# Two token buffers for three and a hardware loop on GpSimd in an expert layer

## The chip, the cores and the metric

The kernel runs on one NeuronCore of a Trainium2 chip. It is written for the engines directly: TensorE (PE), VectorE (DVE), ScalarE (ACT), GpSimd (POOL) and SyncE (SP) each run their own list of instructions and wait for one another at counting semaphores. The metric is the device time of one execution in microseconds (us); the runs of the kernel before gave 881.08, 878.8 and 878.4, with a median of 878.8.

## What is computed

Images are cut into patches and embedded, text tokens are appended, and an attention layer and a mixture-of-experts layer follow. The change touches the last stage alone. Cut to it, the reference reads:

```
probs = softmax(xn @ router_w.T + router_b)
gates, idx = top_k(probs.T, cap)          # 8 experts, each takes cap = 660 tokens of 5280
xe = xn[idx]                              # gather of the rows of each expert
hmid = gelu(xe @ fc1_w.T + fc1_b)         # 660 x 256 -> 660 x 1024
ye = hmid @ fc2_w.T + fc2_b               # 660 x 1024 -> 660 x 256
out = zeros(T, h).at[idx].add(ye * gates) # scatter, added to the rows of each token
out = out / gate_sums
```

The gates are divided by their sums before the scatter, and the scatter adds to the rows of `out`, which hold the attention's result already.

## The kernel before

Everything up to the routing (the span's first 600 us) is untouched. The expert stage works on one expert after the other, each with NA = 6 tiles of A = 110 tokens. Float32 products are made of three products of high and low parts, so each engine has parts to split: ACT writes gelu twice (`hT_hi`, and `h_raw`, one of four buffers), DVE subtracts to `hT_lo` (line 1533).

**TensorE**, for expert e (lines 1115 to 1131): `fc1` groups 0 and 1, `output_rows(e-1, 3..5)`, `slot_values(e+1)` (48 small matmuls which find the token of each slot of the next expert), `fc1` groups 2 to 15, then `fc2` in four quarters with the transposes of the next expert's gathered rows between them. A group of `fc1` is six matmuls of 330 columns. Group n waits for `h_ready` 16e+n-3 (line 1066): DVE must have made `hT_lo` of group n-4 of this expert, for group n writes its bank of PSUM again. So TensorE can be four groups ahead of DVE and no more.

**VectorE**, for expert e from 1 on (`expert`, lines 1549 to 1576): `hidden(e, 0)`, `weigh(e-1, 3..5)`, `hidden(e, 1)`, `tokens(e+1)`, `hidden(e, 2..7)`, and then work for the next expert. `hidden(e, f)` makes `hT_lo` of groups 2f and 2f+1 and splits a piece of W2. `weigh` multiplies rows of the output by their gate into `yw` (line 1511) and counts `y_ready`. `tokens(e+1)` (lines 1486 to 1502) copies what `slot_values(e+1)` left in PSUM and makes of it the token numbers `tok` and the gates `wslot` of expert e+1, with five short instructions.

**GpSimd** issues the indirect DMAs (lines 563 to 590), written out for all experts: `gather(e)` brings the six tiles of expert e from `xn_rows` in DRAM into `xe`, and `scatter(e-1)` adds the six tiles of `yw` to `out`, each as soon as `y_ready` counts it. Both read `tok`. Each scatter tile counts `scattered` by 16 when its data has landed, so 96 per expert.

The tables `slotv`, `tokf`, `tok` and `wslot` have NTB = 3 buffers, and expert e uses number e % 3. `tokens(e)` writes the buffer that expert e-3 used, and therefore waits until the scatters of experts 0 to e-3 have landed (lines 1490 and 1491).

SyncE loads the weights of the experts in a hardware loop (line 432), whose waits compare with register values.

Of the kernel before, what the change touches and what calls it, by code (L numbers as in the profile page):

```python
# [18 lines left out]
D = 256  # L19
# [8 lines left out]
NE, FF = 8, 1024  # L28
# [12 lines left out]
A = 110  # L41
NA = CAP // A
# [2 lines left out]
TPE = NK * SEG  # L45
NV = 5
HALF = CAP // 2
NTB = 3
STEPS, DIGIT, NCAND, ONACT = 10, 8, 7, 3
HALF_STEPS = STEPS // 2  # L50
TOP = 2.0 ** 16
# [74 lines left out]
def build(nc, xT, wl, h0, addrows, clsrows, minus, watt, vecs, rowv, w1, w2, const_f, const_b, out):  # L126
    ctx = ExitStack()
    with ctx:
        def sb(name, shape, dt=F32):
            return ctx.enter_context(nc.sbuf_tensor(name, shape, dt))  # L130

        def sem(name):
            return ctx.enter_context(nc.semaphore(name))
# [38 lines left out]
        def cut(arena, *shape, dt=F32):  # L172
            n = int(np.prod(shape))
            words = n if dt == F32 else n // 2
            v = arena[:, at[0]:at[0] + words]
            at[0] += words
            assert at[0] <= arena.shape[1], at[0]
            if dt != F32:
                v = v.bitcast(dt)
            if len(shape) > 1:  # L180
                names = "abcde"[:len(shape)]
                v = v.rearrange(f"p ({' '.join(names)}) -> p {' '.join(names)}", **dict(zip(names, shape)))
            return v
# [3 lines left out]
        W2 = cut(H, 2, KFF, D)  # L187

        R_ARENA = sb("r_arena", [128, 8576])  # L190
        at[0] = 0
        xT_s = cut(R_ARENA, KF, B * NP)
        wl_s = cut(R_ARENA, KF, D)
        at[0] = 0
        PT = cut(R_ARENA, 4, 4, T)
        yT = cut(R_ARENA, 2, KD, PAIR)
        rS = cut(R_ARENA, KD, T)
        xc = cut(R_ARENA, RT, D)
        xn2 = cut(R_ARENA, 2, RT, D)
        xn2T = cut(R_ARENA, KD, PAIR)  # L200
        at[0] = 0
        yw = cut(R_ARENA, NA, D)
# [15 lines left out]
        SGN = cut(R_ARENA, ONACT, SEGT)  # L218
        at[0] = 4 * 4 * T + 2 * KD * PAIR + KD * T + 3 * RT * D + KD * PAIR
        VAL = cut(R_ARENA, NCOL, NV + 1, dt=BF16)  # L220
        slotv = cut(R_ARENA, NTB, NV, NA)
        tokf = cut(R_ARENA, NTB, NA)
        tok_w = cut(R_ARENA, NTB, NA)
        tok = tok_w.bitcast(I32)
        wslot = cut(R_ARENA, NTB, NA)

        with ExitStack() as early:
# [34 lines left out]
        def bank(i):  # L263
            return ps_all[:, i, :]
# [45 lines left out]
        scattered = sem("scattered")  # L310
# [8 lines left out]
        def apart(eng):  # L319

            eng.sem_inc(passed[eng], 1)
# [117 lines left out]
        def _(pool):  # L439
# [70 lines left out]
            for b in ROUNDS:  # L510
                n, u = divmod(b, 2)
# [48 lines left out]
                    .then_inc(w2_split, 1)  # L560
            pool.wait_ge(warm_in, 16)

            def gather(e):
                pool.wait_ge(tok_ready, e + 1)
                apart(pool)
                for a in range(NA):
                    pool.indirect_dma_start(xe[0:A, a, :], None, xn_rows,  # L567
                                            bass.IndirectOffsetOnAxis(tok[0:A, e % NTB, a:a + 1], 0),
                                            bounds_check=NTOK - 1).then_inc(gathered[a // 3], 16)

            rows_out = out.rearrange("b t d -> (b t) d")

            def scatter(e):
                for a in range(NA):
                    pool.wait_ge(y_ready, NA * e + a + 1)
                    apart(pool)
                    if e > 0 and a == 0:
                        pool.wait_ge(scattered, 16 * NA * e)
                        apart(pool)
                    pool.indirect_dma_start(rows_out, bass.IndirectOffsetOnAxis(tok[0:A, e % NTB, a:a + 1], 0),  # L580
                                            yw[0:A, a, :], None, bounds_check=NTOK - 1,
                                            compute_op=ALU.add).then_inc(scattered, 16)

            gather(0)
            for e in range(1, NE):
                pool.wait_ge(xet_done, 4 * e)
                apart(pool)
                gather(e)
                scatter(e - 1)
            scatter(NE - 1)  # L590

        @block.scalar
# [542 lines left out]
        def _(dve):  # L1136
# [303 lines left out]
            def one_hot_places(e, parts=range(NK)):  # L1440
                iota = kb("iota")[0:A, :].rearrange("p (o a) -> p o a", o=1).to_broadcast([A, SEG, A])
                if e == 1:
                    dve.wait_ge(idxw_done, 1)
                for k in parts:
                    place = b_t[0:A, k * SEG:(k + 1) * SEG].rearrange("p (s o) -> p s o", o=1)\
                        .to_broadcast([A, SEG, A])
                    dve.tensor_tensor(ONEB[0:A, k * SEG:(k + 1) * SEG, :], place, iota, ALU.is_equal)\  # L1447
                       .then_inc(oh_ready, 1)
# [34 lines left out]
                   .then_inc(wslot0_ready, 1)  # L1483
                dve.wait_ge(wslot0_ready, 1)

            def tokens(e):
                u = e % NTB

                dve.wait_ge(idx_done, e + 1)
                if e >= NTB:  # L1490
                    dve.wait_ge(scattered, 16 * NA * (e - NTB + 1))
                dve.tensor_copy(slotv[0:A, u].rearrange("p v a -> p (v a)"), bank(6)[0:A, 0:NV * NA])\
                   .then_inc(tok_chain, 1)
                dve.wait_ge(tok_chain, 4 * e + 1)
                dve.scalar_tensor_tensor(tokf[0:A, u, :], slotv[0:A, u, 1, :], float(A), slotv[0:A, u, 0, :],
                                         ALU.mult, ALU.add).then_inc(tok_chain, 1)
                dve.tensor_tensor(wslot[0:A, u, :], slotv[0:A, u, 2, :], slotv[0:A, u, 3, :], ALU.add)\
                   .then_inc(tok_chain, 1)
                dve.wait_ge(tok_chain, 4 * e + 3)
                dve.tensor_tensor(wslot[0:A, u, :], wslot[0:A, u, :], slotv[0:A, u, 4, :], ALU.add)\  # L1500
                   .then_inc(tok_chain, 1)
                dve.tensor_copy(tok[0:A, u, :], tokf[0:A, u, :]).then_inc(tok_ready, 1)

            def weigh(e, tiles):

                for a in tiles:
                    at_bank, at_col = ((0, 0), (0, D), (1, 0), (4, 0), (4, D), (5, 0))[a]
                    dve.wait_ge(yt_done, NA * e + (2, 2, 3, 5, 5, 6)[a])
                    if e > 0 and a == 0:
                        dve.wait_ge(scattered, 16 * NA * e)  # L1510
                    dve.tensor_scalar(yw[0:A, a, :], bank(at_bank)[0:A, at_col:at_col + D], wslot[0:A, e % NTB, a:a + 1],  # L1511
                                      None, ALU.mult).then_inc(y_ready, 1)

            def low_W1(e, u, parts=range(KD)):
# [13 lines left out]
            def low_hidden(e, parts):  # L1528
                for n in parts:
                    f, j = hidden_order(e)[n]  # L1530
                    cols = slice(j * HALF, (j + 1) * HALF)
                    dve.wait_ge(gelu_done, 32 * e + 2 * n + 2)
                    dve.tensor_tensor(hT_lo[:, f, cols], h_raw[:, n % 4, :], hT_hi[:, f, cols].bitcast(F32),  # L1533
                                      ALU.subtract).then_inc(h_ready, 1)
# [11 lines left out]
                    dve.tensor_tensor(W2_lo[:, f, :], W2[:, u, f, :], W2_hi[:, f, :].bitcast(F32), ALU.subtract)\  # L1546
                       .then_inc(w2_split, 1)

            def expert(e, u, seen, more):

                v = 1 - u
                if e == 0:
                    one_hot_places(1, range(0, 1))
                    low_hidden(0, range(0, 2))
                    one_hot_places(1, range(1, 2))
                    low_hidden(0, range(2, 5))
                    one_hot_places(1, range(2, 3))
                    low_hidden(0, range(5, 2 * SV_AT_FIRST + 2))
                    tokens(1)
                    low_hidden(0, range(2 * SV_AT_FIRST + 2, 2 * KFF))  # L1560
                else:
                    hidden(e, u, seen, range(0, 1))
                    weigh(e - 1, range(3, NA))
                    hidden(e, u, seen, range(1, SV_AT + 1))
                    tokens(e + 1)
                    hidden(e, u, seen, range(SV_AT + 1, KFF))
                low_W1(e + 1, v)
                if more:
                    one_hot_values(e + 2)
                low_xeT(e + 1, range(0, 2))  # L1570
                if more:
                    one_hot_places(e + 2, range(0, 1))
                weigh(e, range(0, 3))
                low_xeT(e + 1, range(2, 4))
                if more:
                    one_hot_places(e + 2, range(1, NK))
# [11 lines left out]
            low_xeT(0, range(2, 4))  # L1588
            first_slot_weights()
            for e in range(NE - 1):  # L1590
                expert(e, e % 2, 16 * (e // 2) + 16, e + 2 < NE)
            hidden(NE - 1, 1, 8 * NE, range(0, 1))
            weigh(NE - 2, range(3, NA))
            hidden(NE - 1, 1, 8 * NE, range(1, KFF))
            dve.wait_ge(tok_chain, 4 * NE)
            weigh(NE - 1, range(NA))

# [48 lines left out]
```

## Time and profile before

| what | value |
|---|---|
| runs, us | 881.08, 878.8, 878.4 (median 878.8) |
| the profiled execution, us | 881.08 |
| its span, us | 879.2 |
| TensorE busy | 744.7 us, 85% |
| VectorE busy | 608.1 us, 69% |
| ScalarE busy | 353.0 us, 40% |
| GpSimd busy | 366.7 us, 42% |
| mean granted clock of TensorE | 0.926 of full speed |

The span is what the profile covers; the execution's own time lies 1.9 us above it. Shares of busy time are means over stages with different limits, so the expert stage (from about 592 us to the end) has to be read by itself. Busy times of neighbouring instructions on one engine overlap a little, as each is counted from its start to its end and the next begins before that. A busy time of TensorE says nothing of its clock, which is given apart: 1.00 is 2.4 GHz and 0.50 is 1.2 GHz.

### The profile page before, as it was taken

To read this page: it belongs to the slowest core of one execution; us is meant where nothing else is said; L and a number is where in the kernel's file an instruction comes from. 1 tells how busy PE (TensorE), PEld (TensorE's weight loads), DVE (VectorE), ACT (ScalarE), POOL (GpSimd) and SP (SyncE) were. 2 spreads that over 40 slices of the span, in tenths; PEclk is the share of its full clock that TensorE was granted. 3 is DMA by queue.
4 is the path that set the end of the run, shared out by engine and by line. 5 is a ranking of instruction groups with operands and counts; after the bars stand their busy time and mean duration, and the time that the engine had idled before them with its cause. 6 is when DMAs were issued, how large, how long until landed. Compare 5 with 4: busy or idle time off the path is not lost. (4 is left out here: it accounts for less than half of the span.)

```text
span 879.2 us, 18596 instructions
## 1 busy us (share of the span) xinstructions
PE 744.7 (85%) x6840; PEld 672.5 (76%) x6840; DVE 608.1 (69%) x1439; ACT 353.0 (40%) x761; POOL 366.7 (42%) x440
## 2 busy tenths in 40 slices
PE   3899999999999999999999621158999999999994
PEld 2678787778877788777887421158999999999994
DVE  1326778787787787877866558767887877877551
ACT  0203434343343433434333125306376475574570
POOL 3113354353553534535344233131556355364444
PEclk8889999999999999999999755559999999999998
DMA  9963575565755657446464171110353453443122
GB/s 290 279 91 61 72 118 91 82 97 88 117 97 89 89 84 119 100 95 82 86 104 75 31 226 48 48 32 7 90 142 43 128 124 60 129 86 47 36 32 32
DMA packets 80685, 82.35 MB, mean 94 GB/s; under 512 B 36161, under 2 KB 74943, under 8 KB 80244
## 3 DMA queue, kind: packets, MB, share of 16 engines
q1 hardware_dynamic: 67980, 66.92, 38.5%
q0 software_dynamic: 11584, 10.96, 8.0%
q10 hardware_dynamic: 1032, 3.30, 1.1%
q8 instruction: 55, 0.90, 0.5%
q14 instruction: 34, 0.28, 0.1%
HBM read 34.59 MB, written 16.22 MB: 58 GB/s over the span
## 5 line engine op out<-in xcount | busy, mean ns | idle before, releaser
L580 POOL DMA_INDIRECT out<-r_arena x48 | 81.3, 1694 | 116.2 <-DVE r_arena L1511 105.8
L641 ACT ACTIVATE r_arena<-ps_all 126x660 f32<-126x660 f32 x128 | 92.3, 721 | 85.0 <-PE ps_all L843 84.8
L505 POOL TENSOR_SCALAR_AFFINE_SELECT r_arena<-r_arena 126x660 f32<-126x660 f32 x128 | 97.6, 768 | 55.5 <-ACT r_arena L641 55.5
L1226 DVE RECIPROCAL r_arena<-ps_all 128x165 f32<-128x165 f32 x64 | 76.1, 1189 | 55.2 <-PE ps_all L858 55.2
L1215 DVE TENSOR_REDUCE mx<-ps_all 128x4 f32<-128x504 f32 (+1 forms) x160 | 104.5, 667 | 12.7 <-PE ps_all L820 11.0
L820 PE MATMUL ps_all<-Kp,Qp 96*65 96x56 f32 (+1 forms) x512 | 91.6, 295 | 0.0
L1533 DVE TENSOR_TENSOR hT_lo<-r_arena,hT_hi 128x330 fp32r<-128x330 f32 x128 | 63.2, 502 | 38.9 <-ACT r_arena L724 38.9
L843 PE MATMUL ps_all<-Qp,Kp 98*126 98x166 f32 x512 | 83.8, 286 | 4.1 <-ACT r_arena L641 2.7
L567 POOL DMA_INDIRECT xe<-xn_rows,r_arena x48 | 60.4, 1257 | 62.1 <-issue 36.5
L1075 PE MATMUL ps_all<-xeT_hi,W_hi 128*128 128x330 f32 x256 | 81.9, 320 | 2.0 <-DVE hT_lo L1533 2.0
L1095 PE MATMUL ps_all<-hT_hi,W_hi 128*128 128x330 f32 x256 | 81.6, 319 | 0.0
L1075 PE MATMUL ps_all<-xeT_lo,W_hi 128*128 128x330 f32 x256 | 81.4, 318 | 0.0
L722 ACT ACTIVATE hT_hi<-ps_all,vec_s 128x330 fp32r<-128x330 f32 x128 | 68.9, 538 | 30.6 <-PE ps_all L1075 29.8
L1075 PE MATMUL ps_all<-xeT_hi,W_lo 128*128 128x330 f32 x256 | 80.7, 315 | 0.0
L1095 PE MATMUL ps_all<-hT_hi,W_lo 128*128 128x330 f32 x256 | 80.5, 314 | 0.0
L1095 PE MATMUL ps_all<-hT_lo,W_hi 128*128 128x330 f32 x256 | 80.4, 314 | 0.0
L619 ACT ACTIVATE q_hi<-ps_all,vec_s 128x166 fp32r<-128x166 f32 x64 | 22.1, 396 | 131.2 <-PE ps_all L781 131.2
L843 PEld LDWEIGHTS ps_all<-Qp,Kp 98*126 98x126 f32 x512 | 68.6, 189 | 7.6 <-ACT r_arena L641 3.7
L820 PEld LDWEIGHTS ps_all<-Kp,Qp 96*65 96x65 f32 (+1 forms) x512 | 67.9, 169 | 5.6
L817 PE MATMUL ps_all<-cb 128*128 128x392 bf16 (+1 forms) x160 | 55.3, 345 | 17.2 <-DVE mx L1215 15.5
L724 ACT ACTIVATE r_arena<-ps_all,vec_s 128x330 f32<-128x330 f32 x128 | 67.9, 531 | 0.0
L858 PE MATMUL ps_all<-r_arena,V 126*32 126x165 f32 x1024 | 61.9, 315 | 1.0 <-POOL r_arena L505 1.0
(174 smaller groups left out, 1694.3 us busy)
## 6 DMA issues: line engine op xcount, KB each, us to landing
H<-w SPq DMA_DIRECT2D x16, 1024.0 KB, 5.6
Qp<-q_hi SPq DMA_DIRECT2D x64, 166.0 KB, 3.9
Kp<-k_hi SPq DMA_DIRECT2D x128, 63.0 KB, 4.1
Qp<-q_lo SPq DMA_DIRECT2D x32, 166.0 KB, 4.7
out<-H SPq DMA_DIRECT2D x16, 330.0 KB
xn_rows<-r_arena SPq DMA_DIRECT2D x16, 330.0 KB
Kp<-k_lo SPq DMA_DIRECT2D x64, 63.0 KB, 4.1
H<-h SPq DMA_DIRECT2D x1, 3360.0 KB, 23.9
```

The lines of the kernel that those rows point to most:

```text
L505: pool.affine_select(PT[0:S, g, :, :], PT[0:S, g, :, :], [[0, 4], [STEP - 1, T]], ALU.is_ge, 0.0, base=STEP - 2, channel_multiplier=-STEP) ...
L580: pool.indirect_dma_start(rows_out, bass.IndirectOffsetOnAxis(tok[0:A, e % NTB, a:a + 1], 0), yw[0:A, a, :], None, bounds_check=NTOK - 1, ...
L641: act.activation(PT[0:S, g, :, :].rearrange("p (k h) t -> p k h t", k=2), pair[:, :, :, 0:T], ACT.Exp, scale=float(HD) ** -0.5).then_inc(e ...
L722: act.activation(hT_hi[:, f, j * HALF:(j + 1) * HALF], bank(n % 4)[:, 0:HALF], ACT.Gelu, bias=b1_s[:, e, f:f + 1]).then_inc(gelu_done, 1)
L724: act.activation(h_raw[:, n % 4, :], bank(n % 4)[:, 0:HALF], ACT.Gelu, bias=b1_s[:, e, f:f + 1]).then_inc(gelu_done, 1)
L820: mm = pe.matmul(dst[0:rows, 2 * j * cols:2 * (j + 1) * cols].rearrange("p (w s) -> p w s", w=2), Qp[0:MROW, q, h, at_row:at_row + rows], ...
L843: mm = pe.matmul(dst[0:S, j * TE:(j + 1) * TE], Kp[0:MROW + 2, q, h, g % 2, :], Qp[0:MROW + 2, q, h, :], start=(j == 0), stop=(j == 1), sk ...
L1075: mm = pe.matmul(bank(n % 4)[:, 0:HALF], w[:, k, f * 128:(f + 1) * 128], x[:, k, cols], start=(i == 0), stop=(i == len(terms) - 1))
L1095: mm = pe.matmul(bank(4 + c)[:, 0:HALF], w[:, f, c * 128:(c + 1) * 128], h[:, f, cols], start=(i == 0), stop=(i == len(terms) - 1))
L1215: dve.tensor_reduce(dst, src, AX.X, ALU.max).then_inc(max_ready, 1)
L1226: dve.reciprocal(rS[:, c, :], bank(2 + c)[:, T:2 * T]).then_inc(rs_sum, 1)
L1533: dve.tensor_tensor(hT_lo[:, f, cols], h_raw[:, n % 4, :], hT_hi[:, f, cols].bitcast(F32), ALU.subtract).then_inc(h_ready, 1)
```

## The change

```
-NTB = 3
...
-        slotv = cut(R_ARENA, NTB, NV, NA)
+        slotv = cut(R_ARENA, 2, NV, NA)
...
-            gather(0)
-            for e in range(1, NE):
+            def regather(e, u):
                 pool.wait_ge(xet_done, 4 * e)
                 apart(pool)
-                gather(e)
-                scatter(e - 1)
-            scatter(NE - 1)
+                gather(e, u)
+
+            gather(0, 0)
+            regather(1, 1)
+            scatter(0, 0, False)
+            with pool.Fori(0, NE // 2 - 1) as it:
+                regather(2 * it + 2, 0)
+                scatter(2 * it + 1, 1, True)
+                regather(2 * it + 3, 1)
+                scatter(2 * it + 2, 0, True)
+            scatter(NE - 1, 1, True)
...
-            def tokens(e):
-                u = e % NTB
+            def tokens(e, u, again):
 
                 dve.wait_ge(idx_done, e + 1)
-                if e >= NTB:
-                    dve.wait_ge(scattered, 16 * NA * (e - NTB + 1))
+                if again:
+                    dve.wait_ge(scattered, 16 * NA * (e - 1))
...
                 else:
                     hidden(e, u, seen, range(0, 1))
-                    weigh(e - 1, range(3, NA))
+                    weigh(e - 1, v, range(3, NA), e > 1)
                     hidden(e, u, seen, range(1, SV_AT + 1))
-                    tokens(e + 1)
+                    tokens(e + 1, v, again)
                     hidden(e, u, seen, range(SV_AT + 1, KFF))
```

VectorE, expert 1, around `tokens(2)`; L1511 is `weigh`, L1533 `hT_lo`, L1492 the first instruction of `tokens`. Before:

```order
L1511 TENSOR_SCALAR r_arena<-ps_all,r_arena 110x256 [waits yt_done] x3
L1543 CAST W_hi<-H 128x256
L1533 TENSOR_TENSOR hT_lo<-r_arena,hT_hi 128x330 [waits gelu_done] x2
L1546 TENSOR_TENSOR W_lo<-H,W_hi 128x256 [waits w2_hi_ready]
L1492 COPY r_arena<-ps_all 110x30 [waits idx_done]
L1495 SCALAR_TENSOR_TENSOR r_arena<-r_arena 110x6 [waits tok_chain]
```

And now, where the lines have moved down by five:

```order
L1516 TENSOR_SCALAR r_arena<-ps_all,r_arena 110x256 [waits yt_done] x3
L1548 CAST W_hi<-H 128x256
L1538 TENSOR_TENSOR hT_lo<-r_arena,hT_hi 128x330 [waits gelu_done] x2
L1551 TENSOR_TENSOR W_lo<-H,W_hi 128x256 [waits w2_hi_ready]
L1497 COPY r_arena<-ps_all 110x30 [waits scattered,idx_done]
L1500 SCALAR_TENSOR_TENSOR r_arena<-r_arena 110x6 [waits tok_chain]
```

Nothing has moved on VectorE; the copy waits for `scattered` besides.

GpSimd, the gather of expert 2 and the scatter of expert 1 behind it (L567 is the gather's DMA, L580 the scatter's). Before:

```order
L567 DMA xe<-xn_rows,r_arena 110x256 [waits xet_done,tok_ready]
L567 DMA xe<-xn_rows,r_arena 110x256 x5
L580 DMA out<-r_arena 5280x256 [waits y_ready,scattered]
L580 DMA out<-r_arena 5280x256 [waits y_ready] x5
L567 DMA xe<-xn_rows,r_arena 110x256 [waits xet_done,tok_ready]
```

And now, with the head of the loop's body (L566 and L579 are the two DMAs):

```order
L563 REGISTER_ALU [waits xet_done]
L566 DMA xe<-xn_rows,r_arena 110x256 [waits tok_ready]
L566 DMA xe<-xn_rows,r_arena 110x256 x5
L574 ISA
L577 REGISTER_ALU [waits y_ready]
L579 DMA out<-r_arena 5280x256 [waits scattered]
L574 REGISTER_ALU
L579 DMA out<-r_arena 5280x256 [waits y_ready]
L574 REGISTER_ALU
L579 DMA out<-r_arena 5280x256 [waits y_ready]
```

The DMAs stand in the same order; each scatter tile has one register instruction ahead of it.

## Rows read from the trace of the kernel before

**Rows 1.** The page: TensorE's slices of the span (22 us each) and granted clock.

```profile
PE   3899999999999999999999621158999999999994
...
PEclk8889999999999999999999755559999999999998
```

**Rows 2.** Expert periods: length, busy us per engine, clock, DMA share, GB/s.

```profile
670.00:704.00 34.00, 34.00 (x264) 33.95 (x262) 27.50 (x62) 20.25 (x42) 17.72 (x12) 1.00 0.43 102
```

**Rows 3.** VectorE's timeline around `tokens(3)`: start, us, engine, line.

```profile
668.98 1.26 DVE L1511 TENSOR_SCALAR r_arena<-ps_all,r_arena 110x256 f32<-110x256 f32 x3
...
673.97 0.18 DVE L1492 COPY r_arena<-ps_all 110x30 f32<-110x30 f32 x1
...
674.84 0.91 DVE L1533 TENSOR_TENSOR hT_lo<-r_arena,hT_hi 128x330 fp32r<-128x330 f32 x2
```

**Rows 4.** GpSimd's timeline in the same stretch.

```profile
670.41 1.57 POOL L580 DMA_INDIRECT out<-r_arena  x1 [2.06 <-DVE r_arena L1511]
...
674.18 1.58 POOL L580 DMA_INDIRECT out<-r_arena  x1 [0.30 <-issue]
676.06 1.64 POOL L567 DMA_INDIRECT xe<-xn_rows,r_arena  x1 [0.30 <-issue]
...
684.13 1.09 POOL L567 DMA_INDIRECT xe<-xn_rows,r_arena  x1 [0.30 <-issue]
```

**Rows 5.** Line 580 over the whole span: the landing of the scatters.

```profile
DMA to landing us min/median/max: 4.0/4.2/6.2
```

**Rows 6.** GpSimd's timeline: the last scatter of all.

```profile
874.24 1.57 POOL L580 DMA_INDIRECT out<-r_arena  x1 [0.30 <-issue]
```

**Rows 7.** Windows of half a microsecond: the last one in which data moves.

```profile
877.50:878.00 0.50, 0.00 (x0) 0.00 (x0) 0.00 (x0) 0.00 (x0) 0.00 (x0) 0.50 0.30 43
```

**Rows 8.** TensorE's timeline where `fc1` group 8 begins (its first weights at 675.39).

```profile
675.39 0.19 PEld L1075 LDWEIGHTS ps_all<-xeT_hi,W_hi 128*128 128x128 f32 x1
675.52 0.32 PE L1075 MATMUL ps_all<-xeT_hi,W_hi 128*128 128x330 f32 x1
```

**Rows 9.** Timeline of the first expert: TensorE waits for `hT_lo` and goes on.

```profile
598.54 0.91 DVE L1533 TENSOR_TENSOR hT_lo<-r_arena,hT_hi 128x330 fp32r<-128x330 f32 x2
...
599.09 0.42 PE L1075 MATMUL ps_all<-xeT_hi,W_hi 128*128 128x330 f32 x1 [1.38 <-DVE hT_lo L1533]
```

**Rows 10.** The registers' instructions at the head of SyncE's loop, line 432.

```profile
L432 SPq FUSED_REGOPS  x3: 64/65/73, 515.1 to 720.0; - x3
```

**Rows 11.** Windows where TensorE's clock (third number from the end) falls or rises.

```profile
12.00:13.00 1.00, 0.47 (x3) 0.05 (x1) 0.42 (x1) 0.00 (x0) 0.00 (x0) 1.00 0.97 347
14.00:15.00 1.00, 0.00 (x0) 0.00 (x0) 0.00 (x0) 0.00 (x0) 0.00 (x0) 0.94 1.05 387
28.00:29.00 1.00, 0.00 (x0) 0.00 (x0) 0.00 (x0) 0.99 (x2) 0.00 (x0) 0.77 0.92 218
29.00:30.00 1.00, 0.29 (x1) 0.32 (x2) 0.00 (x0) 0.45 (x2) 0.35 (x2) 0.50 1.76 406
35.00:36.00 1.00, 1.00 (x5) 0.80 (x4) 1.00 (x4) 0.00 (x0) 0.00 (x0) 0.82 0.77 215
504.00:506.00 2.00, 0.11 (x1) 0.00 (x0) 1.71 (x7) 0.00 (x0) 0.00 (x0) 1.00 0.18 42
506.00:508.00 2.00, 0.00 (x0) 0.00 (x0) 0.54 (x3) 0.00 (x0) 1.04 (x2) 0.60 0.45 131
594.00:596.00 2.00, 2.00 (x11) 2.00 (x11) 2.00 (x6) 0.96 (x2) 0.00 (x0) 0.71 0.00 0
```

**Rows 12.** TensorE's timeline: the first `fc1` matmuls, at half clock.

```profile
592.73 0.62 PE L1075 MATMUL ps_all<-xeT_hi,W_hi 128*128 128x330 f32 x1
...
593.15 0.48 PE L1075 MATMUL ps_all<-xeT_lo,W_hi 128*128 128x330 f32 x1
...
594.80 0.48 PE L1075 MATMUL ps_all<-xeT_lo,W_hi 128*128 128x330 f32 x1
```

**Rows 13.** The chain of waits: a quarter of `fc2` at full clock.

```profile
798.30 3.64 PE ps_all L1095 x24
```

More of the change, by code:

```diff
@@ L187, in build @@
         W2 = cut(H, 2, KFF, D)
-        R_ARENA = sb("r_arena", [128, 8576])
+        R_ARENA = sb("r_arena", [128, 8520])
         at[0] = 0
@@ L220, in build @@
         VAL = cut(R_ARENA, NCOL, NV + 1, dt=BF16)
-        slotv = cut(R_ARENA, NTB, NV, NA)
-        tokf = cut(R_ARENA, NTB, NA)
-        tok_w = cut(R_ARENA, NTB, NA)
+        slotv = cut(R_ARENA, 2, NV, NA)
+        tokf = cut(R_ARENA, 2, NA)
+        tok_w = cut(R_ARENA, 2, NA)
         tok = tok_w.bitcast(I32)
-        wslot = cut(R_ARENA, NTB, NA)
+        wslot = cut(R_ARENA, 2, NA)
         with ExitStack() as early:
@@ L561, in _, with gather @@
             pool.wait_ge(warm_in, 16)
-            def gather(e):
+            def gather(e, u):
                 pool.wait_ge(tok_ready, e + 1)
@@ L567, in gather, with scatter @@
                     pool.indirect_dma_start(xe[0:A, a, :], None, xn_rows,
-                                            bass.IndirectOffsetOnAxis(tok[0:A, e % NTB, a:a + 1], 0),
+                                            bass.IndirectOffsetOnAxis(tok[0:A, u, a:a + 1], 0),
                                             bounds_check=NTOK - 1).then_inc(gathered[a // 3], 16)
             rows_out = out.rearrange("b t d -> (b t) d")
-            def scatter(e):
+            def scatter(e, u, again):
                 for a in range(NA):
@@ L576, in scatter @@
                     apart(pool)
-                    if e > 0 and a == 0:
+                    if again and a == 0:
                         pool.wait_ge(scattered, 16 * NA * e)
                         apart(pool)
-                    pool.indirect_dma_start(rows_out, bass.IndirectOffsetOnAxis(tok[0:A, e % NTB, a:a + 1], 0),
+                    pool.indirect_dma_start(rows_out, bass.IndirectOffsetOnAxis(tok[0:A, u, a:a + 1], 0),
                                             yw[0:A, a, :], None, bounds_check=NTOK - 1,
                                             compute_op=ALU.add).then_inc(scattered, 16)
-            gather(0)
-            for e in range(1, NE):
+            def regather(e, u):
                 pool.wait_ge(xet_done, 4 * e)
                 apart(pool)
-                gather(e)
-                scatter(e - 1)
-            scatter(NE - 1)
+                gather(e, u)
[8 more added lines that the diff above has]
+            scatter(NE - 1, 1, True)
         @block.scalar
@@ L1502, in tokens, with weigh @@
                 dve.tensor_copy(tok[0:A, u, :], tokf[0:A, u, :]).then_inc(tok_ready, 1)
-            def weigh(e, tiles):
+            def weigh(e, u, tiles, again):
                 for a in tiles:
@@ L1508, in weigh @@
                     dve.wait_ge(yt_done, NA * e + (2, 2, 3, 5, 5, 6)[a])
-                    if e > 0 and a == 0:
+                    if again and a == 0:
                         dve.wait_ge(scattered, 16 * NA * e)
-                    dve.tensor_scalar(yw[0:A, a, :], bank(at_bank)[0:A, at_col:at_col + D], wslot[0:A, e % NTB, a:a + 1],
+                    dve.tensor_scalar(yw[0:A, a, :], bank(at_bank)[0:A, at_col:at_col + D], wslot[0:A, u, a:a + 1],
                                       None, ALU.mult).then_inc(y_ready, 1)
@@ L1547, in hidden, with expert @@
                        .then_inc(w2_split, 1)
-            def expert(e, u, seen, more):
+            def expert(e, u, seen, more, again):
                 v = 1 - u
@@ L1558, in expert @@
                     low_hidden(0, range(5, 2 * SV_AT_FIRST + 2))
-                    tokens(1)
+                    tokens(1, 1, again)
                     low_hidden(0, range(2 * SV_AT_FIRST + 2, 2 * KFF))
@@ L1572, in expert @@
                     one_hot_places(e + 2, range(0, 1))
-                weigh(e, range(0, 3))
+                weigh(e, u, range(0, 3), again)
                 low_xeT(e + 1, range(2, 4))
@@ L1590, in _ @@
             for e in range(NE - 1):
-                expert(e, e % 2, 16 * (e // 2) + 16, e + 2 < NE)
+                expert(e, e % 2, 16 * (e // 2) + 16, e + 2 < NE, e > 0)
             hidden(NE - 1, 1, 8 * NE, range(0, 1))
-            weigh(NE - 2, range(3, NA))
+            weigh(NE - 2, 0, range(3, NA), True)
             hidden(NE - 1, 1, 8 * NE, range(1, KFF))
             dve.wait_ge(tok_chain, 4 * NE)
-            weigh(NE - 1, range(NA))
+            weigh(NE - 1, 1, range(NA), True)
 def kernel(**inputs):
```

## The prediction

> **What bounds the kernel now.** I read the page first, for the slices of the span: TensorE is busy to nine tenths or more from about 592 us nearly to the end, at full clock in the last third [rows 1]. Then the windows over one expert's period: in 34 us TensorE is busy for all 34.00, VectorE for 27.5, GpSimd for 17.7 [rows 2]; the other periods from 636 to 806 read the same. So the expert stage is TensorE's, without a gap. What another engine does there costs nothing until TensorE runs out of work, and then it costs in full. Last I read the timelines of VectorE, GpSimd and TensorE around one call of `tokens`, as the change puts a wait there.
>
> **The new wait.** `tokens(3)` begins at 673.97 [rows 3]. From now on it needs all six scatters of expert 1. The last three of them can't start before `weigh` at 668.98 has made their tiles [rows 3]; GpSimd issues them at 670.41, 672.29 and 674.18 [rows 4]. So the last one is issued 0.21 us after VectorE arrives; in all six periods that distance is 0.19 to 0.21. A scatter lands 4.2 us (4.0 to 6.2) after its issue [rows 5]. Counted from the instruction's start: the very last one starts at 874.24, its data moves until just before 878.0, and the span ends at 879.2 [rows 6, 7], which leaves no room for 4.2 us counted from its end, 875.8. The copy thus starts no earlier than 674.18 + 4.2 = 678.4 where it started at 673.97: VectorE loses 0.21 + 4.2 = 4.4 us. Add 0.1 for what lies between the landing and the copy and for the loop (below): 4.5 us. The bounds are 4.2 (landing in 4.0) and 6.4 (landing in 6.2); I stay at the median, since nothing else loads the queues there.
>
> **Who waits behind it.** On VectorE, all of `hidden(e, 2..7)` stands behind `tokens`. `hT_lo` of group 4 begins at 674.84 in the trace before [rows 3], and TensorE's group 8 needs it. That group's first weights load at 675.39 and its first matmul starts at 675.52 [rows 8]. How long TensorE takes to go on once `hT_lo` is there is seen in the first expert: it starts 0.55 us after the start of the DVE instruction (598.54 to 599.09) [rows 9]. 674.84 + 0.55 is 675.39, exactly when the weights loaded. TensorE's lead of four groups is thus used up to within 0.13 us today, and a restart costs about as much, since weights are no longer loaded ahead. The delay of VectorE becomes TensorE's delay one for one: **4.5 us per expert, 6 experts, 27 us**. Below nothing I don't go: the only thing taken away is a wait of the old `tokens` that was long met.
>
> **What comes after, in each period.** VectorE has less to do per pair of groups than TensorE and catches up; its next inputs come from TensorE and ScalarE and shift with them. On GpSimd, the gather of the next expert stands behind the scatter and waits for `tokens`: it began at 676.06 [rows 4] and will begin at about 678.4 + 0.8 (the five instructions lie between 673.97 and 674.84 [rows 3]) + 0.9 (as from the end of the first tile of `weigh` to the first scatter) = 680.1, 4.0 us later, while those who need its rows are 4.5 later. Its last DMA would be issued at 684.13 + 4.0 = 688 and land a few us on, and the transposes that read it stand behind three quarters of `fc2`, past 695 as things are now. No cost. SyncE's weight loads wait for VectorE's splits and shift with all else.
>
> **The loop on GpSimd.** Each scatter tile of experts 1 to 6 has one register instruction more. Its price on GpSimd isn't in the trace. On SyncE such an instruction takes 0.065 us [rows 10]; the whole 0.30 us ahead of a scatter [rows 4] holds a wait, the counting by `apart` and the issue, so one more step should stay below 0.3, and not below zero. Two of them lie between the tile that `weigh` releases and the last: 0 to 0.6 us per expert, in five of the six periods (`scatter(0)` is outside the loop). I take the 0.1 added above, by SyncE's row, and keep the other end: up to 2.5 us more in all. The jump back lies between a scatter and a gather that must now wait 3.9 us for `tokens` anyway, which hides it. The shorter program takes nothing off TensorE's list, so it gains nothing. The smaller arena moves addresses only.
>
> **TensorE's clock.** Here is a second cost. In the expert stage the clock is 1.00 [rows 2]. Elsewhere it falls to 0.50 when TensorE lacks work: near 15 us the last matmul ends at 12.5 and the clock falls at 14.9; at 504.1 the last matmul ends and it falls at 506.4; at 28.5 it falls in a microsecond without any matmul [rows 11]. (These are points inside the windows, worked out from their mean clock: 0.60 over 506 to 508 is 0.4 us at 1.00 and 1.6 at 0.50.) The wait of 1.38 us in the first expert was survived [rows 9]. Waits of 2.3 to 2.4 us were enough for a fall; 4.5 us is longer, and I expect a fall **in each of the six**. The Trainium skill's page "TensorE: Matmul & The Clock Gate", section "HAM oscillation — how this bites in real kernels", tells of the same pattern, matmuls in bursts between waits for DMA with a fall in every pass; by it the sum is the one with the clock in it, and without it the 27 us alone, which is the first rival below.
>
> What a fall costs: the clock stays low after TensorE has gone on. It was low from 28.5 to 35.4, 6.8 us, though work came back at 29.7; in the first expert, with `fc1` from 592.7 on, it was back at 595.2, 2.5 us later [rows 11, 12]. If it falls 2.3 us or somewhat more into the wait of 4.5 and stays low for 6.8, TensorE works at half clock for 4.6 us or, with a fall 3.4 us into the wait, for 5.7; the shortest case is 2.5. I take 4.9, since a fall with a restart 1 to 2 us behind it is most like the case at 28.5. At half clock `fc1` starts a matmul each (594.80 - 593.15)/6 = 0.275 us [rows 12], at full clock one takes 3.64/24 = 0.152 [rows 13]: 45% of the low time is lost. 4.9 x 0.45 = 2.2 us per expert, six times: **13 us** (bounds: 2.5 x 0.45 x 6 = 7 and 5.7 x 0.45 x 6 = 15).
>
> **The sum.** 27 + 13 = 40 us. On the profiled execution that is a span of 879 + 40 = 919 and a time of 921; it was the slowest of three, 2.3 us above the median, and the prediction is made on the median: 878.8 + 40 = **919**.
>
> **The rivals.**
>
> 1. *The clock holds.* TensorE waits but keeps its clock, in all or most of the six. For: the waits before that it survived, though none was over 1.4 us with dense work around it. Against: three falls after 2 to 3 us. Time: 878.8 + 27 = 906, to 911 with a fall in two of six.
> 2. *GpSimd's loop is slow.* Register instructions, waits with register values or the start of a pass delay the scatters by 1 us or more in each expert, and every bit of it is VectorE's wait. For: no row shows them on GpSimd. Against: SyncE's loop. With 1 to 3 us in five or six periods: 925 to 937. A landing of 6.2 instead of 4.2 gives 12 us more, 931, by the same path.
> 3. *Not slower.* The wait is met before VectorE arrives, so `tokens` starts as before and TensorE sees nothing: 879. That needs the last scatter issued 4.2 us earlier, at 669.8 where it was at 674.18; it decides at the point where the six scatters have landed by 674.0. `weigh` at 668.98 allows the first of the last three at 670.4 at best, so this fails unless the count of `scattered` doesn't mean what I read in the code. Then the loop alone is left, within 0.3%.
> 4. *Half of it is given back.* TensorE's four groups of lead are worth more than I read, or the stage after the stall has slack: each expert pays 2 to 3 us without a fall of the clock, 12 to 18 us in all, 891 to 897. The rows of the windows, 34.00 of 34.00, speak against it.
>
> **How the numbers follow.** My forecast (both costs, 912 to 926) has 0.66; rival 1 (903 to 912) 0.14; rival 2 (926 to 940) 0.11; rival 3 0.04; rival 4 0.05. The range reaches to the case without the clock, 905, and into rival 2, 929: left out are rivals 3 and 4 and most of rival 2, under 0.2. A measurement of this kernel tells 0.3% (2.6 us) from no change. Slower by more than that: 0.66 + 0.14 + 0.11 + 0.05 less a little, 0.95; within it 0.04; faster 0.01, as no step of the change takes anything off the path.
>
> **What would show it.** In the profile after, the copy of `tokens` (now line 1497) should be preceded by an idle time of 4.2 to 4.7 us that ends with the scatter, six times; TensorE should wait six times 4 to 5 us for `hT_lo` (now line 1538), always at group 8 of `fc1`; the clock should fall in each and the period from one `tokens` to the next grow from 34.2 to about 41 us. GpSimd's scatters should stand 1.9 us apart as before; 2.2 or more speaks for rival 2. The span up to 636 us should not change. I am wrong if TensorE waits elsewhere, or if its clock stays at 1.00 in the periods.

## The result and the profile after

The changed kernel takes 918.03 us (median of 4 runs, 917.41 to 920.11); the kernel before, beside it, 878.6. The ratio is 1.0455, with a 95% interval of 1.0418 to 1.0492: 39.4 us slower. The interval leaves some 3 us on either side of that. The profiled execution of the kernel after has a span of 916.1 us and took 917.84.

The page of the kernel after: busy time by engine, TensorE's slices and its clock.

```profile
PE 758.9 (83%) x6840; PEld 685.4 (75%) x6840; DVE 609.1 (66%) x1439; ACT 354.0 (39%) x761; POOL 374.2 (41%) x440
...
PE   4898999999999999999996213588989898988994
...
PEclk8899999999999999999997555599989898989897
```

The nines of [rows 1] are broken by eights, and so is the clock: five of the six periods show as an eight, and the first, with its shorter fall (below), still rounds to a nine. VectorE's busy time is what it was (609.1 to 608.1), so the loss is waiting. TensorE has the same 6840 matmuls but 14 us more of busy time, as matmuls at half clock last longer (below).

The waits of the kernel after, from 600 us on: engine, line, what it waited for, us in total, times, the longest.

```profile
PEld ps_all L1081 <- DVE hT_lo L1538: 26.1, 6, 4.5
DVE r_arena L1497 <- DMA out<-r_arena: 25.8, 6, 4.4
PE ps_all L1081 <- DVE hT_lo L1538: 24.5, 6, 4.2
```

VectorE waits for the scatters in front of the copy of `tokens`, six times, 25.8 us; TensorE then waits for `hT_lo`, six times, 24.5 us. Before, from 600 us on, there is no row of the first kind, as the copy follows its neighbour without a gap, and TensorE waits for `hT_lo` once, for 0.6 us in the first expert:

```profile
PE ps_all L1075 <- DVE hT_lo L1533: 0.6, 1, 0.6
```

VectorE's timeline in expert 2, which answers to [rows 3]:

```profile
677.04 0.42 DVE L1551 TENSOR_TENSOR W_lo<-H,W_hi 128x256 fp32r<-128x256 f32 x1
681.76 0.19 DVE L1497 COPY r_arena<-ps_all 110x30 f32<-110x30 f32 x1 [4.30 <-DMA out<-r_arena]
...
682.61 0.91 DVE L1538 TENSOR_TENSOR hT_lo<-r_arena,hT_hi 128x330 fp32r<-128x330 f32 x2
```

GpSimd's timeline there, as [rows 4]:

```profile
673.82 1.57 POOL L579 DMA_INDIRECT out<-r_arena  x1 [2.08 <-DVE r_arena L1516]
675.70 1.58 POOL L579 DMA_INDIRECT out<-r_arena  x1 [0.30 <-issue]
677.59 1.58 POOL L579 DMA_INDIRECT out<-r_arena  x1 [0.30 <-issue]
683.48 2.94 POOL L566 DMA_INDIRECT xe<-xn_rows,r_arena  x1 [4.32 <-DVE r_arena L1507]
```

The last scatter starts at 677.59, the copy at 681.76: 4.17 us, the landing of [rows 5]. The scatters stand 1.88 us apart, in the loop as before in the written-out list. The first tile of the gather behind the wait keeps GpSimd for 2.94 us where it was 1.64 [rows 4], for a reason that no run here shows; TensorE doesn't wait for the gathered rows in this kernel.

TensorE's timeline: the last matmul of `fc1` group 7, and the first of group 8, which answers to [rows 8]:

```profile
678.76 0.31 PE L1081 MATMUL ps_all<-xeT_hi,W_lo 128*128 128x330 f32 x1
683.16 0.64 PE L1081 MATMUL ps_all<-xeT_hi,W_hi 128*128 128x330 f32 x1 [4.08 <-DVE hT_lo L1538]
683.60 0.48 PE L1081 MATMUL ps_all<-xeT_lo,W_hi 128*128 128x330 f32 x1
```

From start to start it is 4.40 us where 0.15 is the pace: the delay is 4.25 us. Over the six gaps (4.36, 4.40, 4.32, 4.40, 4.52, 4.37) it is 26.4 - 0.9 = 25.5 us. The matmuls behind the gap last 0.48 us instead of 0.31, as those at half clock do in [rows 12].

Windows of 2 us of the kernel after, around two of the six falls (clock: third number from the end):

```profile
642.00:644.00 2.00, 1.03 (x6) 1.03 (x7) 1.97 (x9) 0.00 (x0) 0.70 (x1) 0.94 0.02 4
646.00:648.00 2.00, 2.00 (x12) 2.00 (x11) 0.85 (x4) 1.26 (x3) 1.39 (x3) 0.71 0.20 56
680.00:682.00 2.00, 0.00 (x0) 0.00 (x0) 0.21 (x2) 0.25 (x1) 0.00 (x0) 0.82 0.40 51
688.00:690.00 2.00, 2.00 (x14) 2.00 (x14) 1.47 (x4) 1.42 (x4) 1.51 (x2) 0.97 0.21 56
```

In the first period the clock falls at 643.8, after TensorE has gone on, and is back at 647.2: 3.4 us of work at 1.2 GHz. In the second it falls at 681.3, within the wait, and is back at 688.1, 4.9 us behind the restart. The other four are like the second, with 5.2 to 5.3 us of work at half clock. Together 29.3 us, of which 45% is lost (a matmul starts each 0.275 us instead of 0.152): 13.2 us.

25.5 + 13.2 = 38.7 us of the 39.4 measured. The spans themselves differ by 36.9 only, as this execution reached the first copy of `tokens` at 608.2 and the one of before at 610.7, in a part that the change doesn't touch:

```profile
L1492 DVE COPY r_arena<-ps_all x7: 181/182/183, 610.7 to 810.7; 110x30 f32<-110x30 f32 x7
L1497 DVE COPY r_arena<-ps_all x7: 184/189/190, 608.2 to 845.2; 110x30 f32<-110x30 f32 x7
```

From there to the end it is 307.9 to 268.5, again 39.4.

### The profile page after: what moved, and what is told of

It reads as the page before. It is cut to its first block and busy times, and to the rows that moved or that the text cites. A ratio compares the mean times of both kernels' runs of the same rounds, so it can differ in the third digit from the quotient of the medians.

```text
span 916.1 us, 18658 instructions
## 1 busy us (share of the span) xinstructions
PE 758.9 (83%) x6840; PEld 685.4 (75%) x6840; DVE 609.1 (66%) x1439; ACT 354.0 (39%) x761; POOL 374.2 (41%) x440
## 5 line engine op out<-in xcount | busy, mean ns | idle before, releaser
L579 POOL DMA_INDIRECT out<-r_arena x48 | 79.9, 1664 | 124.1 <-DVE r_arena L1516 113.7
L1081 PE MATMUL ps_all<-xeT_hi,W_hi 128*128 128x330 f32 x256 | 88.6, 346 | 26.6 <-DVE hT_lo L1538 26.6
L566 POOL DMA_INDIRECT xe<-xn_rows,r_arena x48 | 69.2, 1443 | 86.2 <-DVE r_arena L1507 51.5
L1081 PE MATMUL ps_all<-xeT_lo,W_hi 128*128 128x330 f32 x256 | 86.8, 339 | 0.0
L1081 PE MATMUL ps_all<-xeT_hi,W_lo 128*128 128x330 f32 x256 | 86.2, 337 | 0.0
L1081 PEld LDWEIGHTS ps_all<-xeT_hi,W_hi 128*128 128x128 f32 x256 | 54.2, 212 | 28.7 <-DVE hT_lo L1538 28.7
```

The source lines that it names most:

```text
L566: pool.indirect_dma_start(xe[0:A, a, :], None, xn_rows, bass.IndirectOffsetOnAxis(tok[0:A, u, a:a + 1], 0), bounds_check=NTOK - 1).then_in ...
L1081: mm = pe.matmul(bank(n % 4)[:, 0:HALF], w[:, k, f * 128:(f + 1) * 128], x[:, k, cols], start=(i == 0), stop=(i == len(terms) - 1))
```

## The experiments

Three theories were to be told apart: that the wait itself (25.5 us) and the clock behind it (13.2 us) make the loss; that the loop on GpSimd carries a part; and that the clock is a by-product which costs little. Ratios are to the kernel before, in the same rounds.

**The wait without the loop.** The kernel before with two buffers:

```
-NTB = 3
+NTB = 2
```

> The kernel before with NTB = 2 and nothing else: GpSimd's list stays written out, so only the wait of tokens on the scatters is new. My theory (the wait and the clock that falls behind it make all of the loss, the loop costs nothing): the time of the changed kernel, 916 to 920 us, ratio to before 1.042 to 1.049; VectorE idle six times 4.3 us before the copy of tokens; TensorE's clock falls in all six periods. Rival (the loop on GpSimd carries a part of the loss): clearly under 916, by what the register instructions and jumps cost.

Measured: 918.91 us, ratio 1.0473 (1.0438 to 1.0508). Its waits, from 600 us on:

```profile
DVE r_arena L1492 <- DMA out<-r_arena: 25.9, 6, 4.5
PE ps_all L1075 <- DVE hT_lo L1533: 24.6, 6, 4.3
```

The clock falls in all six periods here too. The whole loss is there without a loop, within the 3 us of the interval.

**The loop without the wait.** Three buffers; GpSimd's loop of two passes with three experts each:

```
+            with pool.Fori(0, 2) as it:
+                for j in range(3):
+                    regather(3 * it + 2 + j, (2 + j) % 3)
+                    scatter(3 * it + 1 + j, (1 + j) % 3, True)
```

> The loop alone: three buffers as before, GpSimd's loop of two passes with three experts each, so that each buffer number is a constant; waits with register values and one register instruction per scatter as in the changed kernel, but tokens waits one expert less, as before. My theory: as the kernel before, 879 us, within 0.3%; no fall of the clock in the periods. Rival (the loop costs time on GpSimd): the scatters stand over 1.9 us apart, or the gathers start later; 882 to 895 us.

Measured: 878.46 us, ratio 0.9999 (0.997 to 1.0028). The loop costs nothing that can be measured, with some 2.5 us of doubt. It is not the very loop of the change (two passes for three), but its waits and its register instruction per scatter are the same. The rows of the changed kernel say why: per line, the registers' instructions on GpSimd with their ns (min/median/max) and the first and last start.

```profile
L574 POOLq ALU_OP  x30: 32/32/35, 665.6 to 878.7; - x30
...
L591 POOLq COMPARE_BRANCH  x3: 40/53/53, 715.9 to 879.5; - x3
```

A register instruction takes 32 ns and a compare with its jump 53, and the DMAs still stand 0.30 us apart.

**The wait with TensorE kept at work.** The changed kernel, with matmuls that nobody reads between groups 7 and 8 of `fc1`:

```
+                if 1 <= e < NE - 1:
+                    fc1(e, range(split, 8))
+                    for i in range(28):
+                        pe.matmul(bank(7)[:, 0:HALF], W1_hi[:, 0, 0:128], xeT_hi[:, 0, 0:HALF], start=True, stop=True)
+                    fc1(e, range(8, 2 * KFF))
```

> The changed kernel with 28 matmuls on TensorE that nobody reads (330 columns each, into a bank of PSUM that is free there), between group 7 and group 8 of fc1 of experts 1 to 6: 28 x 0.152 = 4.3 us, as long as TensorE waits there. The wait is as long as before but TensorE isn't idle. My theory: the clock stays at 1.00 and its share of the loss is gone: 918 - 13 = 905 us (903 to 908). Rival (the clock's share is small, the wait makes all of the 39 us): 916 to 920 us, for the filler hides in the wait.

Measured: 903.2 us, ratio 1.0312 (1.0276 to 1.0348). VectorE still waits 25.8 us for the scatters, but TensorE is never idle. The window over the period after 681 us, of the changed kernel and then of this one:

```profile
681.00:722.00 41.00, 36.70 (x264) 36.38 (x264) 27.82 (x61) 20.38 (x42) 19.13 (x12) 0.92 0.37 85
```

```profile
681.00:722.00 41.00, 41.00 (x310) 40.82 (x309) 29.79 (x67) 22.74 (x49) 21.07 (x14) 1.00 0.38 88
```

With 168 matmuls more the kernel is 14.8 us faster than the changed one (918.03 to 903.2), and 15.7 faster than the kernel with two static buffers, which ran in the same rounds (918.91); its clock stays at 1.00 in all six periods. That is the clock's share, measured by itself, to some 3 us, so it agrees with the 13.2 of the trace. Over the kernel before of these rounds (878.23) 25.0 us remain, as the medians have it (24 to 31 by the ratio), for the wait of 25.5.

**Half of the filler.** 14 matmuls instead of 28, so that TensorE idles for the last 2.0 us only.

> As with 28 matmuls that nobody reads, but 14 (2.1 us) ahead of group 8: TensorE works for half of the wait and idles for the other 2.1 us. The delay by the wait is the same 4.25 us per expert. If the clock holds, 903 us as with 28; if it falls in each, 915. By the waits seen so far (1.4 us survived, 2.3 not) I expect it to hold in most periods: 903 to 908.

Measured: 912.36 us, ratio 1.037 (1.0305 to 1.0436), more than I expected. TensorE idled for 1.96 to 2.11 us, and the clock fell in four of the six periods. Windows around the second of them:

```profile
686.00:688.00 2.00, 2.00 (x12) 2.00 (x13) 2.00 (x7) 0.72 (x2) 1.78 (x1) 0.83 0.00 0
690.00:692.00 2.00, 2.00 (x13) 2.00 (x12) 1.18 (x4) 1.42 (x4) 1.67 (x2) 0.81 0.35 104
```

TensorE had gone on at 685.9, after 2.06 us of idling, and worked at 1.00 for 1.4 us more before the clock fell at 687.3, to come back at 690.8. Four such falls of 3.4 us cost 6.1 us, and the wait 25.5: 910.0 over 878.4, where the interval is 905 to 917. A wait of 2 us is thus not safe here. Nor does the length alone decide: the clock fell behind the wait of 1.96 and held behind one of 2.06. What decides is open.

**`tokens` earlier and later.** Where VectorE's call of `tokens` stands sets how long it waits:

```
-                    hidden(e, u, seen, range(1, SV_AT + 1))
+                    hidden(e, u, seen, range(1, TOK_AT + 1))
                     tokens(e + 1, v, again)
-                    hidden(e, u, seen, range(SV_AT + 1, KFF))
+                    hidden(e, u, seen, range(TOK_AT + 1, KFF))
```

The changed kernel has it behind `hidden` 1. With TOK_AT = 0:

> The other way: tokens right behind weigh, ahead of hidden 1. VectorE waits from about 670.2 to 678.3 on the scale of the trace before, 8.1 us; TensorE needs group 2's hT_lo for group 6 at 673.7 and gets it at about 679.8: 6.1 us per expert, 37 us in all. The clock falls in each, 2 to 3.4 us into the wait, so less of the low stretch is left for work than with 4.25 us: 1.5 to 2 us per expert, 9 to 12 in all. Sum 46 to 49: 924 to 927 us. If the clock's cost were the same as before it would be 929, without it 915.

With TOK_AT = 2:

> Tokens behind hidden 2: VectorE waits 3.0 us instead of 4.3, TensorE 2.3 to 2.5 us at group 10 instead of 4.25: 15 us in six periods. If the clock falls in each as in the changed kernel, 2 us more per period: 905 us. If it holds for a wait of this length: 894 us. I expect falls in most of them, as waits of 2.3 to 2.4 us were enough in the trace before: 898 to 906.

With TOK_AT = 3:

> Tokens behind hidden 3: VectorE arrives at about 677.1 on the scale of the trace before, and waits until 678.4, 1.3 us. TensorE needs group 8's hT_lo (behind hidden 4) for group 12 at 679.2 and gets it at 679.8: 0.6 us per expert, and the clock holds. The gather is 3.4 us later against TensorE than before, a little beside the weight loads: up to 0.5 us more. Sum 6 x (0.6 to 1.1) = 4 to 7 us: 882 to 886 us. Rival (tokens' place matters only by the scatter wait): 4 us, 882 us.

With TOK_AT = 4:

> The changed kernel with tokens(e+1) on VectorE three steps of hidden later (behind hidden 4 instead of behind hidden 1); TensorE's slot_values stay where they are. VectorE arrives 3 x 1.83 = 5.5 us later less its 0.7 us of tokens, at about 4.9 us behind the old place, when the scatters have landed (4.2 to 4.4 us behind it). My theory: no wait, no fall of the clock, 879 us within 0.5%; the gather starts 1 us later than in the changed kernel, which nobody sees. Rival (the gather's lateness matters, or the two buffers cost something else): 885 us or more, with TensorE waiting at the transposes of the next expert.

| `tokens` behind | VectorE waits in all, us | TensorE idle for `hT_lo`, us | clock falls, of six periods | time, us | ratio, interval |
|---|---|---|---|---|---|
| `weigh` (0) | 48.6 | 37.5 | six | 930.53 | 1.0558, 1.0497 to 1.0618 |
| `hidden` 1 (the change) | 25.8 | 24.5 | six | 918.03 | 1.0455, 1.0418 to 1.0492 |
| `hidden` 2 | 17.0 | 15.7 | four | 902.65 | 1.0261, 1.0206 to 1.0316 |
| `hidden` 3 | 4.9 | 3.7 | none | 884.36 | 1.0062, 1.0031 to 1.0093 |
| `hidden` 4 | none | none | none | 887.65 | 1.0126, 1.0097 to 1.0155 |

(At 0, some 2 us of TensorE's idling lie outside the six gaps, which sum to 35.4.) The first four rows follow the sum, each over the kernel before of its rounds. At 0 the six gaps are 5.8 to 6.0 us of idling and 36.3 us of delay, and 26.2 us of work at half clock cost 12: 927, where 930.5 was measured, with an interval of 922 to 933. The falls came 2.0 to 5.1 us into the wait, more scattered than the 2 to 3.4 that I expected. At 2, 16.7 us of delay and 16 us at half clock, 7 us: 902 for 902.7. Its third wait is 3.4 us since one scatter landed late (3.6 us of waiting at VectorE); of the other five, 2.3 to 2.7 us, the clock held behind one of 2.26 and one of 2.41 and fell behind one of 2.27. At 3, 3.7 us for `hT_lo` and 1.9 for gathered rows, the first sign of what the next row shows: 884 for 884.4, slower by 0.3 to 0.9%.

```profile
PE ps_all L1060 <- DMA xe<-xn_rows,r_arena: 1.9, 2, 1.4
```

One thing stands outside the six periods. In the traces at 2, 3 and 4 and with half of the filler, the clock is low for 3.4 us in the first expert as well, from the end of `slot_values` with its 48 small matmuls on (600.6 to 604.0 in the trace at 3), with waits of TensorE of under 1 us ahead of it; the traces of the kernel before and of the changed one have no such fall. It costs 1.5 us where it comes. So a fall doesn't need a wait of 2 us either.

The last row is a miss. The wait is gone, yet 9 us remain (9.4 by the medians, 8.5 to 13.6 by the ratio). The half-clock stretch in the first expert can be 1.5 us of that. Its waits on TensorE make 6.9:

```profile
PE ps_all L1060 <- DMA xe<-xn_rows,r_arena: 6.9, 5, 1.6
```

It waits for the gathered rows of the next expert. The gather's place and SyncE's weight loads, in the timelines of GpSimd and SyncE, and the transpose that waits on TensorE:

```profile
684.59 1.09 POOL L566 DMA_INDIRECT xe<-xn_rows,r_arena  x1 [0.30 <-issue]
...
684.64 0.38 SPq L429 DMA_DIRECT2D H<-w  x1
687.22 0.37 SPq L426 DMA_DIRECT2D H<-w  x1
...
690.92 0.79 PE L1060 MATMUL ps_all<-cf,xe 110*128 110x110 f32 x6 [1.16 <-DMA xe<-xn_rows,r_arena]
```

The third tile is issued at 684.59 and TensorE goes on at 690.92, 6.3 us later, while the median landing of this line is 3.2 in the kernel before (at most 6.7) and 3.9 here. Two loads of 1 MB run beside it, and from 687 to 690 the DMA engines are at a share of 1.03 to 1.10:

```profile
687.00:688.00 1.00, 1.00 (x9) 1.00 (x8) 0.97 (x4) 0.00 (x0) 0.94 (x1) 1.00 1.03 355
```

**The same with the loads held.** One wait more on SyncE ahead of each load of W2:

```
                 sp.wait_ge(w2_split, KFF * e - KFF)
                 apart(sp)
+                sp.wait_ge(gathered[1], 48 * e)
+                apart(sp)
```

> The kernel with tokens behind hidden 4 (887.7 us, no wait on VectorE, but TensorE waits 1.2 to 1.6 us per expert for the gathered rows), and one wait more on SyncE: each load of W2 holds until the gather of the next expert has landed, so that the two loads of 1 MB no longer run beside it. My theory (the gather, 4.6 us later than before, has come to lie beside the weight loads, and its third tile lands after 6.3 us instead of 3.2): TensorE's waits for the gather go, 879 to 881 us. Rival (the gather is simply issued too late): 886 to 889 us, as its third tile is issued at the same time.

Measured: 877.13 us, ratio 0.9983 (0.9953 to 1.0012). The third tile of that gather is issued as late as it was, the loads of weights start behind the gather, and TensorE's wait is gone. The third tile, the two loads, and what is left ahead of the line of transposes (1062 here):

```profile
685.37 1.09 POOL L568 DMA_INDIRECT xe<-xn_rows,r_arena  x1 [0.30 <-issue]
693.71 0.37 SPq L431 DMA_DIRECT2D H<-w  x1
694.46 0.37 SPq L426 DMA_DIRECT2D H<-w  x1
```

```profile
  issue: 0.9, 1
  DVE xeT_lo L1532: 0.6, 1
```

So it was the weight loads beside the gather, not its late issue alone. This version has two buffers and GpSimd's loop and takes the time of the kernel before; it is 41 us faster than the changed kernel, and no faster than the one before beyond the noise.

**A control.** The kernel before with the held loads alone.

> The kernel before with nothing but the held loads of W2: a control for the version with tokens behind hidden 4. If holding the loads gains nothing by itself, this is 878 us within 0.3%, and the two buffers and the loop cost nothing there. If it gains 1 to 3 us by itself, that version has hidden a loss of the same size.

Measured: 877.69 us, ratio 0.9989 (0.9969 to 1.001). Holding the loads gains nothing that can be told from noise, so it doesn't hide a loss of the two buffers.

## Why the prediction was right, and where it was off

**The bound.** TensorE was the bound of the stage and had no slack: VectorE's waits of 4.3 us each came out as 4.25 us of TensorE's and in the time.

**The new wait.** Predicted 4.5 us per expert, measured 4.3 on VectorE and 4.25 on TensorE: 25.5 us for 27. The 0.1 us that I added for the wake-up and the loop wasn't there (4.17 us from the scatter's start to the copy, no more than the median landing), and the landing was to be counted from the instruction's start, as the end of the span had said [rows 6, 7]. TensorE waited at group 8, at the place that the lead of four groups gives.

**The loop.** Predicted 0.1 us per expert and up to 2.5 us in all; measured nothing (878.46 for 878.23), and two static buffers lose as much as the change. The second rival falls.

**The clock.** It fell in all six periods. Predicted 13 us; the trace gives 13.2 and the filler 14.8. In five periods it went as I had drawn it: a fall 2.2 to 2.6 us into the wait, 6.8 us at half clock, 5.0 to 5.3 of them work. In the first it did not: the clock held through the wait, fell 0.8 us behind the restart and was back after 3.4 us. I took 4.9 for all, and the mean was 4.9 (29.3 / 6) since a little more in five made up for the one; that the sum came out at 13 was in part luck. The case of a fall 3.4 us into the wait, the upper bound of 15, rested on no row, and no period here was like it. The step underneath was coarser than its result too: I took waits of 2.3 us for about the least that brings a fall, and the filler showed falls after 2.0. The Trainium skill ("TensorE: Matmul & The Clock Gate", section "HAM oscillation — how this bites in real kernels") tells of a kernel in which a wait for DMA brings a fall in every pass. This case agrees for waits of 4 us and of 6 us, six of six each; with waits of 2 to 3.4 us it was four of six, twice. The first rival, 906 us without the clock, failed; the filler version, built to hold the clock, took 903.

**The sum.** 919 predicted, 918.03 measured; 27 + 13 predicted, 25.5 + 13.2 seen. The wait was 1.5 us under the forecast, and 0.7 us of the loss stand in neither term of the trace, so the errors partly cancel; the forecast is closer than its terms.

**A step that didn't matter here but was wrong.** I gave the gather a slack of several us, because "the transposes that read it stand behind three quarters of `fc2`, past 695". That holds for the second half of the rows. The first half is read behind two quarters, at 690, and needs the third tile by then. In the changed kernel TensorE shifts along with the gather, so nobody saw it; with `tokens` behind `hidden` 4 the gather alone was 4.6 us later and came to lie beside the weight loads, TensorE waited 6.9 us for it, and the kernel took 9 us more. My expectation for that run carried the same error.

**The rivals.** *Not slower* failed where I had said that it decides: the last scatter was issued after VectorE arrived, by 0.13 us in expert 2 (677.46 to 677.59). *Half given back* failed too: the delay was 4.25 us per expert and the clock fell. A slow loop (the second) is ruled out above.

## What to carry to other kernels

A buffer less turns into a wait for its last reader, and when that reader is a DMA, its landing counts, not its issue: look how far the writer stands behind the issue, and how much work is queued behind the writer. Either move the writer behind the landing and then look again at what it feeds, or keep the buffer. A wait in which TensorE idles can cost more than its length, here 2.2 us on top of 4.25, since the clock fell. The hardware loop that came with the smaller buffer was free, and so, with the writer moved and the loads held, were the two buffers.

## What the runs showed of the hardware that was not expected

- Waits of TensorE of 2.0 us brought a fall of its clock from 2.4 to 1.2 GHz four times in six, and the fall came up to 1.4 us after TensorE had gone on, at full work. The length of the wait didn't decide it: one of 2.41 us passed without a fall, one of 1.96 us didn't.
- Work that nobody needs, 28 matmuls per expert in TensorE's wait, made the kernel 14.8 us faster.
- A tile of the indirect gather, 110 rows, with a median landing of 3.2 us in the kernel before, took 6.3 us from its issue to TensorE's going on beside two loads of 1 MB, at a DMA share of up to 1.10.
- On GpSimd a register instruction takes 32 to 35 ns and a compare with its jump 40 to 53 ns; a loop over the issue of DMAs with waits on register values shows no cost (ratio 0.9999, 0.997 to 1.0028).
